# Cross-attention and routed experts on one core: a new order of token sets, routing on raw logits, and two experts moved behind the slot tiles

## The edit

The sets become four tiles (routed), two tiles (dense), two tiles (routed). The order of the work on every engine follows them. The routing of routed tokens is done on logits of the raw residual stream with a centred gate, without the step that shuts groups; the scale of the norm enters with the gap between the two best logits. Each slot row carries a target and that gap, and the weight is computed behind the gather. The residual and the running attention are one state (`base`, `x1`) that GpSimd prepares. The mask bias moves from ScalarE to GpSimd. Six dense experts stand before the slot tiles, two behind them. The gather's addresses are loaded in one instruction. In the code `g` is GpSimd, `s_` ScalarE, `v` VectorE, `pe` TensorE.

```diff
-SETS = ((0, 2), (2, 6), (6, 8))
+SETS = ((0, 4), (4, 6), (6, 8))
+SOONER = 6
-SOONER = 8
-ROW = P + 4
+ROW = P + 2
...
+            begin = [sp.alloc_register(f"begin{j}") for j in range(ST)]
             sp.wait_ge(first_ok, 1)
+            sp.load(begin, first_i[0:1, 0:ST])
             sp.wait_ge(rows_sent, TOP * AT * 16)
             for j in range(ST):
-                begin = sp.value_load(first_i[0:1, j:j + 1], min_val=0, max_val=SLOTS)
-                sp.dma_start(slots[:, j, :], slots_d[bass.ds(begin, P), :]).then_inc(slot_in[j], 16)
+                at = sp.snap(begin[j], min_val=0, max_val=SLOTS)
+                sp.dma_start(slots[:, j, :], slots_d[bass.ds(at, P), :]).then_inc(slot_in[j], 16)
...
+                def bias(n):
+                    c0, cw = PIECES[n]
+                    g.tensor_scalar(key_bias[:, c0:c0 + cw], mask_i[:, c0:c0 + cw], MASKED, -MASKED, ALU.mult,
+                                    ALU.add).then_inc(bias_ok, 1)
...
+                for h in range(2):
+                    pool.wait_ge(share_in, 2 * h + 2)
+                    wide = [P, HT, P]
+                    g.tensor_tensor(base[:, four(h), :], x_b[:, four(h), :],
+                                    new_share[:, four(h)].unsqueeze(2).to_broadcast(wide), ALU.mult).then_inc(base_chain, 1)
...
-            for s in (1, 2):
-                pool.wait_ge(norm2_x, SETS[s][1])
-                pool.wait_ge(row_ok, 4 * s)
...
+            pool.wait_ge(row_ok, 2)
+            pool.wait_ge(place_ok, 1)
+            for t in range(0, D0):
+                if t == D0 - 1:
+                    pool.wait_ge(norm2_var, 3)
+                    root_offset(those(2), norm2_rstd, 4)
+                pool.wait_ge(norm2_x, TOP * (t + 1))
+                for k in range(TOP):
+                    send(t, k)
+            pool.wait_ge(row_ok, 4)
+            pool.wait_ge(place_ok, 2)
+            for t in range(D0, AT):
...
-            def bias(n):
-                c0, cw = PIECES[n]
-                s_.activation(key_bias[:, c0:c0 + cw], mask_i[:, c0:c0 + cw], ACT.Identity, scale=MASKED,
-                              bias=neg_big[:, :]).then_inc(bias_ok, 1)
...
+            def route(s):
+                dve.wait_ge(logit_ps, 2 if s else 1)
+                ahead(s)
+                v.tensor_scalar(chosen_b[:, those_sent(s), :], small(s, 64), float(TOP), None,
+                                ALU.is_lt).then_inc(chosen_ok, 1)
+                lead(s, gap[:, those(s)], gap_ok)
...
                 attended(0)
                 squares(0)
+                dve.wait_ge(later_ok, 8)
+                route(0)
+                attended(1)
+                squares(1)
+                places(0)
...
+                attended(2)
-            residuals(2)
             squares(2)
-            route_combine(0)
+            combine()
             for e in range(SOONER):
                 gated(e)
+                if e == 0:
+                    route(2)
                 if e > 0:
                     weighed(e - 1)
                 if e == 1:
-                    route_groups(1)
-                    route_experts(1)
-                if e == 3:
-                    places(1)
-                    route_groups(2)
-                    route_experts(2)
-                if e == 4:
                     places(2)
+                if e == 2:
                     slot_tiles()
...
             for e in range(SOONER):
                 gate_up(e)
                 if e == 0:
-                    normed(1)
+                    raw(2)
+                if e == 1:
+                    gates(2)
                 if e == 2:
-                    normed(2)
-                if e == 3:
-                    ranks(1)
-                    gates(2)
+                    ranks(2)
                 if e > 0:
                     down_product(e - 1)
```

More of the change, by code:

```diff
@@ L164, in xattn_ffn @@
         part = sb("part", [P, NT])
+        kept = sb("kept", [P, NT])
         total = sb("total", [P, NT])
         inv = sb("inv", [P, NT])
-        acc = sb("acc", [P, NT, P])
+        old_share = sb("old_share", [P, NT])
+        new_share = sb("new_share", [P, NT])
+        base = sb("base", [P, NT, P])
         x1 = sb("x1", [P, NT, P])
-        r8 = [sb(f"r8_{i}", [P, HT, E]) for i in range(5)]
+        r8 = [sb(f"r8_{i}", [P, HT, E]) for i in range(4)]
         gap = sb("gap", [P, NT])
-        lean = sb("lean", [P, NT])
+        lean = sb("lean", [P, DENSE])
         comb = sb("comb", [P, DENSE, E])
@@ L226, in xattn_ffn, with size @@
-        LAST = (PAIRS, PAIRS + BT, 2 * PAIRS + BT)
+        def size(s):
+            return SETS[s][1] - SETS[s][0]
+        STEPS = [(s, kt, min(HT // size(s), BT - kt)) for s in range(3) for kt in range(0, BT, HT // size(s))]
+        LAST = [sum(s <= n for s, _, _ in STEPS) for n in range(3)]
+        PLACES = ((0, 2), (2, D0), (D1, NT))
+        BACK = [(0, 2), (2, D0), (D0, AT)]
         def p_bank(n):
@@ L275, in _ @@
             rows = x.rearrange("(t p) d -> p t d", p=P)
-            for h, done in ((0, x0_in), (1, x1_in)):
-                sp.dma_start(x_n[:, four(h), :], rows[:, four(h), :]).then_inc(done, 16)
+            sp.dma_start(x_n[:, four(0), :], rows[:, four(0), :]).then_inc(x0_in, 16)
             register = block_count(sp)
@@ L315, in _ @@
             sp.wait_ge(inner_sent, ST * 16)
[L316 to L319, removed]
+            for n, (a0, a1) in enumerate(BACK):
+                sp.dma_start(inner_n[:, a0:a1, :, :].rearrange("p t k c -> p (t k) c"),
+                             back[:, TOP * a0:TOP * a1, :]).then_inc(back_in[n], 16)
             sp.wait_ge(y_ok, DENSE * E)
-            sp.dma_start(rows[:, 0:DENSE, :], x1[:, 0:DENSE, :]).then_inc(out_sent, 16)
-            for n in range(2):
-                t0, t1 = DENSE + n * AT // 2, DENSE + (n + 1) * AT // 2
+            sp.dma_start(rows[:, D0:D1, :], x1[:, D0:D1, :]).then_inc(out_sent, 16)
+            for n, (t0, t1) in enumerate(PLACES):
                 sp.wait_ge(sum_ok, n + 1)
                 sp.dma_start(rows[:, t0:t1, :], x1[:, t0:t1, :]).then_inc(out_sent, 16)
-            sp.wait_ge(out_sent, 48)
+            sp.wait_ge(out_sent, (1 + len(PLACES)) * 16)
         @block.gpsimd
@@ L349, in _, with root, root_offset @@
                 chain = Chain(pool, later_chain)
-                for h in range(2):
-                    pool.wait_ge(norm_var, h + 1)
-                    g.tensor_tensor(rstd[:, four(h)], var[:, four(h)], neg_half[:, :], ALU.pow).then_inc(norm_rstd, 1)
+                def root(where, done):
+                    g.tensor_tensor(rstd[:, where], var[:, where], neg_half[:, where], ALU.pow).then_inc(done, 1)
+                def root_offset(where, done, before):
+                    root(where, done)
+                    pool.wait_ge(done, before + 1)
+                    chain.step(g.tensor_tensor(leaning[:, where], mv[:, where, 0], rstd[:, where], ALU.mult))
+                    g.tensor_scalar(offset[:, where], leaning[:, where], -1.0, None, ALU.mult).then_inc(done, 1)
+                def bias(n):
+                    c0, cw = PIECES[n]
+                    g.tensor_scalar(key_bias[:, c0:c0 + cw], mask_i[:, c0:c0 + cw], MASKED, -MASKED, ALU.mult,
+                                    ALU.add).then_inc(bias_ok, 1)
+                pool.wait_ge(norm_var, 1)
+                root(four(0), norm_rstd)
+                pool.wait_ge(m_in, 16)
+                bias(0)
+                pool.wait_ge(norm_var, 2)
+                root_offset(four(1), norm_rstd, 1)
+                bias(1)
+                bias(2)
                 pool.wait_ge(col_in, 16)
@@ L403, in _ @@
[L403 to L414 removed]
+                pool.wait_ge(xb_ok, 1)
@@ new lines, in _ @@
+                for h in range(2):
[3 more added lines that the diff above has]
+                                    new_share[:, four(h)].unsqueeze(2).to_broadcast(wide), ALU.mult).then_inc(base_chain, 1)
+                    g.tensor_tensor(x1[:, four(h), :], x1[:, four(h), :],
+                                    old_share[:, four(h)].unsqueeze(2).to_broadcast(wide), ALU.mult).then_inc(base_chain, 1)
+                    pool.wait_ge(base_chain, 2 * h + 2)
+                    g.tensor_tensor(base[:, four(h), :], base[:, four(h), :], x1[:, four(h), :],
+                                    ALU.add).then_inc(base_ok, 1)
@@ new lines, in _, with send @@
+                for s in range(2):
+                    pool.wait_ge(norm2_var, s + 1)
+                    root_offset(those(s), norm2_rstd, 2 * s)
+            pool.wait_ge(blank_in, 16)
+            def send(t, k):
+                g.indirect_dma_start(slots_d, bass.IndirectOffsetOnAxis(ap=place_i[:, k, t:t + 1], axis=0),
+                                     row[:, k, t, :], None).then_inc(rows_sent, 16)
+            pool.wait_ge(row_ok, 2)
[7 more added lines that the diff above has]
+                    send(t, k)
@@ L415, in _ @@
+            pool.wait_ge(row_ok, 4)
```

(146 more changed lines are left out.)

448 lines of the change are left out of this document (183 added, 265 removed).

## The program it belongs to

```python
x = x + xattn(layernorm(x), ctx, ctx, mask)     # Q, K, V, softmax over kept keys, @ Wo + bo
h = layernorm(x)                                 # second norm
scores = softmax(h @ gate_w.T)                   # 8 experts in 4 groups of 2
gmask = top 2 groups by their largest score
topk_w, topk_ids = top_k(where(gmask, scores, 0), 2); topk_w /= topk_w.sum(-1)
gate, up = split(einsum('th,eih->tei', h, w13)) # 256 and 256
act = silu(gate) * up * combine[:, :, None]      # combine: topk_w at topk_ids, else 0
x = x + einsum('tei,ehi->th', act, w2)
```

## Baseline

| what | value |
|---|---|
| time, median of 3 (range) | 152.74 us (152.17 to 153.36) |
| profiled execution: time, span | 152.4 us, 150.6 us |
| TensorE (PE) busy | 112.5 us, 75% of the span |
| VectorE (DVE), ScalarE (ACT), GpSimd (POOL) busy | 82.9, 58.0, 57.1 us |
| blank fill of the slots, one transfer of 3234 KB | 18.3 us to landing |
| scatters to slots, 12; to results, 19 | 978 and 957 ns each on GpSimd |

### Profiler output for the unedited kernel

One profiled execution on the slowest core, in us unless ns is written; L12 is line 12 of the kernel. 1 busy time (PEld: TensorE's weight loads), 2 busy tenths in 40 slices (PEclk: granted clock), 3 DMA queues, 4 the chain that ended last, 5 costly groups with the idle time before them and its releaser, 6 DMA issues.

```text
span 150.6 us, 2419 instructions
## 1 busy us (share of the span) xinstructions
PE 112.5 (75%) x649; PEld 89.0 (59%) x649; DVE 82.9 (55%) x333; ACT 58.0 (39%) x133; POOL 57.1 (38%) x85
## 2 busy tenths in 40 slices
PE   0795958899899969999998495704996998995000
PEld 0441744688676446778988394703785887984000
DVE  0748790675084714676797887411646667653022
ACT  0329162576463974237341011101354455542000
POOL 6203008999940200012100577720025566577200
PEclk9999996899999999999999869965599999999655
DMA  4939700000059997000000011112223331111183
GB/s 111 302 58 377 331 2 0 0 4 0 0 146 310 275 276 159 0 0 0 2 4 0 18 54 54 54 40 54 57 71 109 81 99 39 35 52 52 36 243 105
DMA packets 16204, 13.59 MB, mean 90 GB/s; under 512 B 1360, under 2 KB 15056, under 8 KB 16064
## 3 DMA queue, kind: packets, MB, share of 16 engines
q1 hardware_dynamic: 14624, 11.05, 26.4%
q0 software_dynamic: 992, 2.06, 4.2%
q10 hardware_dynamic: 576, 0.34, 0.8%
HBM read 7.56 MB, written 5.89 MB: 89 GB/s over the span
## 4 chain that ended last, share of the span: by engine, by line
PE 39%; DVE 15%; issue 11%; DMA 11%; POOL 8%; SPq 7%; ACT 6%; POOLq 0%; DVEq 0%
POOL slots_d L413 7%; PE bank L968 6%; PE bank L914 5%; PE bank L916 5%; PE bank L915 5%; PE bank L957 4%; PE bank L1158 4%; DMA keys_t<-in_ctx_t 3%; SPq L310 3%; DMA p_t<-inner_d 3%; SPq L311 3%; PE bank L1017 2%; PE bank L1146 2%; DMA slots_d<-row,place_i 2%; DMA inner_d<-prob,target_i 1%
## 5 line engine op out<-in xcount | busy, mean ns | idle before, releaser
L418 POOL DMA_INDIRECT inner_d<-prob,target_i x19 | 18.2, 957 | 23.7 <-DVE prob L875 17.2
L968 PE MATMUL bank<-p_t,keys_n 128*128 128x256 f32 (+1 forms) x60 | 20.1, 452 | 0.0
L604 DVE CUSTOM_DVE_ANT_0 prob<-bank,key_bias 128x512 f32<-128x512 f32 (+1 forms) x24 | 13.8, 600 | 10.3 <-PE bank L916 10.3
L433 ACT ACTIVATE p_t<-bank 128x512 f32<-128x512 f32 x20 | 11.7, 592 | 15.5 <-PE bank L957 15.5
L413 POOL DMA_INDIRECT slots_d<-row,place_i x12 | 11.7, 978 | 14.9 <-DVE row L780 11.6
L957 PEld LDWEIGHTS bank<-ident,prob 128*128 128x128 f32 x80 | 9.7, 140 | 7.8 <-issue 6.3
L863 DVE TENSOR_TENSOR prob<-prob,bank 128x256 f32<-128x256 f32 x19 | 8.0, 420 | 9.4 <-ACT prob L547 9.4
L957 PE MATMUL bank<-ident,prob 128*128 128x128 f32 x80 | 12.1, 273 | 1.2 <-ACT p_t L433 0.7
L437 ACT ACTIVATE prob<-prob,shift 128x1280 f32<-128x1280 f32 x8 | 10.9, 1360 | 4.3 <-DVE shift L608 4.3
L547 ACT ACTIVATE prob<-bank 128x256 f32<-128x256 f32 x19 | 7.3, 383 | 13.7 <-PE bank L916 13.7
L914 PE MATMUL bank<-k_p_hi,q_p_hi 128*128 128x512 f32 (+1 forms) x24 | 10.7, 444 | 2.2 <-DVE q_p_lo L589 2.2
(11 more groups left out here) (178 smaller groups left out, 257.6 us busy)
## 6 DMA issues: line engine op xcount, KB each, us to landing
slots_d<-blank SPq DMA_DIRECT2D x1, 3234.0 KB, 18.3
w_f<-in_w_t SPq DMA_DIRECT2D x1, 2048.0 KB, 9.3
prob<-slots_d SPq DMA_DIRECT2D x19, 66.0 KB, 1.9
w_f<-in_w_t SPq DMA_DIRECT2D x1, 1024.0 KB, 7.0
p_t<-inner_d SPq DMA_DIRECT2D x2, 384.0 KB, 4.1
keys_n<-in_ctx_n SPq DMA_DIRECT2D x1, 640.0 KB, 4.8
x_n<-in_x SPq DMA_DIRECT2D x2, 256.0 KB, 3.8
keys_t<-in_ctx_t SPq DMA_DIRECT2D x2, 256.0 KB, 5.2
```

Of the source, the lines that this page charges most:

```text
L418: g.indirect_dma_start(inner_d, bass.IndirectOffsetOnAxis(ap=target_i[:, j:j + 1], axis=0), inner[:, j, :], None).then_inc(inner_sent, 16)
L433: s_.activation(p_t[:, n % RING_P, :], p_bank(n)[:, :], ACT.Copy).then_inc(t_ok, 1)
L604: v.tensor_tensor_reduce(prob[:, i, c0:c0 + cw], bank[n][:, 0:cw], key_bias[:, c0:c0 + cw], -SCALE, HIGHEST, ALU.add, ALU.min, low[:, i, n ...
L968: last = mm(bank[O_BANK[s]][:, 0:wide], keys_n[:, kt + k, :], p_t[:, n % RING_P, k * wide:(k + 1) * wide], start=kt + k == 0, stop=kt + k ...
```

## On the chip

The kernel now needs 15.2% less time.

The kernel after takes 129.75 us (median of four runs, 129.24 to 129.83), against 152.98 us before: a ratio of 0.848, 95% interval 0.844 to 0.852. The profiled execution took 129.83 us, with a span of 128.1 us. Where the runs of one kernel spread by more than 1.5%, the shortest ones are given beside the median.

A forecast was written before the change was run, and what follows sets the result against it. The prediction took the serial route after the attention (choose experts, scatter, gather, multiply, scatter back, read and add) as the bound. Its sum was 152.7 - 18 - 6 = about 129 us, range 122 to 138.

The forecast's parts named there:

- Scatters that leave during the attention: Before the attention's end: eight of the twelve scatters (1.2 us each) leave while other sets are still on TensorE.
- Four scatters and shorter routing: From attention to slots: 14 us rather than 22, then 5 of scatters and 2.5 of landing; slots ready near 82.
- Six dense experts fit in that gap: Between the attention's end and the slots being ready: six dense experts fit there on TensorE; no separate size given.
- The two experts behind the tiles: After the slot tiles: two dense experts move there, where TensorE is idle anyway; no separate size given.
- The gathers' rate: Tile stage: loading 19 addresses at once removes 0.64 us per tile, so the stage takes near 30 us instead of 36.
- The low clock at the tiles' start: Start of the tile stage: the low clock is kept, within the near 30 us forecast for that stage.
- The attention: End of attention: last product's copy taken as 61.4 us in the old kernel, with attention ending around 60 after.
- The fear that GpSimd's added work would delay the blank fill of the slots: GpSimd: fill, then dense experts, 25 us later would use up the gains, about 154 us; slower by over 1%: 0.03.
- 18 + 6: The forecast's two savings: slots ready about 18 us earlier, and 6 us off the tile stage.

## Review

### Why the prediction was right, and where it was not

The total was right: 129 us forecast, 129.75 measured, in the range of 122 to 138. The mechanism was right too. The main cause is a shorter way from the attention to the slot tiles: from the copy of the last attention product to the first product of a slot tile the old kernel needed 36.9 us and the new one 23.0, which is 13.9 of the 22.5 us that the span lost. But the terms of the sum were partly wrong, and that the total came out within 1 us is in part luck: their errors cancelled.

- Scatters that leave during the attention: right. Eight of twelve have left by 72 us, and the four-scatter rest starts at 73.1 instead of twelve at 83.7. With the four-tile routed set put last again the kernel took 136.03 us; of what that cost, 2.5 us lay in the attention itself and 3.8 between its last copy and the first tile's product.
- Four scatters and shorter routing: forecast 14 us from the attention to the places (the slot numbers of the tokens) instead of 22; it was 10.1 instead of 21.3, from the copy of the set that holds up the scatters to its places (62.2 to 72.3; before, 61.3 to 82.6). The slots, forecast for 82 us, were filled when the first gather left at 79.3, 21 us earlier than before and not 18. With the last set routed on normalized rows again the first gather came at 85.3 and the kernel took 135.59 us; part of that was TensorE standing 4.9 us in front of the transposes. The group step itself is small: six steps of VectorE from 74.39 to 75.8 us in the old trace, 1.4 us.
- "Six dense experts fit in that gap": wrong. The first gathered tile landed some 2 us after 79.3, and the second product of the sixth expert ended at 83.3 us, 2 us later still, so the dense experts, and no longer the slots, hold the first tile. With all eight in front the way from the attention to the first tile's product grew by 4.7 us, and the kernel took 135.66 us (133.04 to 136.94). The two experts behind the tiles were placed rightly: they run while the last results travel, and the stretch from the last tile's product to the end stayed at 16 us.
- The gathers' rate, forecast as 6 us: wrong in size and in kind. The 0.64 us per gather came from reading the chain's last gather (112.6 us) as the nineteenth, but it was the eleventh; the nineteen were issued from 101.1 to 121.5, 1.13 us apart, faster than the tiles' 1.48. The tile stage shortened by 3.1 us. Of that 2.3 are two pauses in which VectorE worked out the rows that results are scattered to (distances between tiles of 3.17 and 2.10 us instead of 1.48), and the gathers' rate counted only in the first of them, where VectorE waited 1.13 us for the last gather of a group of seven. With each address read by itself again the kernel took 131.22 us, and only one wait of 1.09 us came back. The low clock at the tiles' start was kept, as forecast, in a shorter form: a granted clock of 0.66 over five microseconds for 0.53 over ten.
- The attention: the forecast took the copy at 61.4 us for the last one. It was the four-tile set's; the last came at 67.5, and 62.2 after. Of these 5.3 us the sum held at most 1.4 (from 61.4 to "around 60"), without a reason. The old kernel made the second half's queries late, and VectorE stood 4.8 us in front of a score for that; with these queries early and nothing else changed, the old kernel's last copy came at 64.3 us and it took 149.55 us against 152.09. The other 2.1 us stay open.
- The fear that GpSimd's added work would delay the blank fill of the slots: not so, but close. The fill was issued at 35.0 us and took 24.0, so it landed at 59.0; GpSimd was busy until 59.6 with the root for the dense set, and the first scatter left at 60.5.

So the sum was 18 + 6, where it should have read 19.2 (5.3 + 13.9) up to the first tile's product and 3.3 (3.1 + 0.2) behind it. No single part of the change carries the result: putting back the order of the sets, the routing on normalized rows, or the two experts costs 3 to 7 us each. What two of them put back together would cost was not run. Putting only the last set's routing back to its old place behind the dense experts moved the first gather by 3.7 us against the attention, and the first tile's product by 0.9, in runs of 129.56 to 132.31 us: the rest was hidden, since the dense experts held the tiles anyway. They in turn are held by routing: TensorE waited 1.55 us, until 77.8, for VectorE to add an expert's result, which VectorE did only after its steps for the slot tiles.

Much of this hangs on program order. The Trainium skill's page "PSUM — Partial Sum Buffer" (section "Engine vs sequencer instructions") states that the queues of ScalarE, VectorE and GpSimd are strictly first in, first out, and that matmuls start in program order. The traces agree: in the old kernel nine target steps held VectorE's product for the next tile 1.1 us after its factor was ready, and with the last set routed on normalized rows its transposes made TensorE stand 4.9 us, with the dense experts behind them.

### What to carry to other kernels

When a serial path of routing stands behind a long stage, let the larger part of the tokens finish that stage first, and give what stays behind as few steps and transfers as possible; filler work goes where the engine idles, in just the amount that fits, and the surplus behind the bulk. Ask of every filler whether it still ends before what it fills the time for: here six experts already ended 2 us after the first gathered tile had landed, and that also hid up to 2.9 us of other delays. Filler and routing share VectorE too, so its steps for the one hold up the other. When stages are read from a chain, look up the first and last start of each group before a rate or an end is taken from it.

### What the runs showed of the hardware

Nineteen register values loaded in one instruction took 1.78 us, and that lay under the last scatters (76.1 to 77.9 us); loaded one by one, each took 0.27 us (median), and the gathers went out 1.13 us apart instead of 0.55. The Trainium skill's page "DMA: Bandwidth & Descriptors" (section "Latency and other measured facts") gives a floor of about 600 ns for such a load (`tensor_load`). The traces show less (264 to 388 ns in the kernel before), and the measurement decides.

The start of the same program can differ by 1.4 us and more. In the run with each address read by itself, TensorE's timeline has these lines:

```profile
6.32 0.77 PE L1070 MATMUL bank<-w_all 128*128 128x128 f32 x2 [0.16 <-DMA col<-in_cols]
...
10.29 1.91 PE L960 MATMUL bank<-keys_t,w_all 128*128 128x512 f32 x2
```

In the kernel after, the second key product is

```profile
9.91 1.16 PE L962 MATMUL bank<-keys_t,w_all 128*128 128x512 f32 x2
```

A pause of 0.16 us, in front of work that this edit does not touch, was followed by a key product of 1.91 us instead of 1.16, and the first score came 1.4 us later (14.88 for 13.49). The granted clock reads 1.00 in these windows of both runs, so the column does not explain it. The run with eight experts in front began in the same way; its first score came at 14.96. That the pause is the cause is not shown: in the run with the last set's routing put back, the same first product also started late (6.25 us for 6.07 in the kernel after), and the first score came earliest of all, at 12.82.

The clock at the start of the tiles also differed between runs of nearly the same work. TensorE paused 0.85, 0.82 and 0.68 us just before the first tile's product both in the kernel after and in the run with each address read by itself; in 85 to 90 us the granted clock then was 0.66 in the one, between its two levels, and 1.00 in the other, the upper level (2.4 GHz), and the first three distances between tiles took 4.91 and 3.68 us.
